# Masking by predicated copies in two tails, query tiles loaded by quads, feed-forward layers 3 and 4 in pairs

### Which function is being tuned?

```python
dots = jnp.einsum('bthd,bsd->bths', qi, ki)
idx_scores = (jax.nn.relu(dots) * wi[:, :, :, None]).sum(axis=2)
causal = jnp.triu(jnp.ones((s, s), dtype=bool), 1)
_, top_idx = jax.lax.top_k(jnp.where(causal[None], -jnp.inf, idx_scores), K)          # K = 128
allow = ...at[..., top_idx].set(True)
scores = jnp.einsum('bthd,bshd->bhts', q, k) / jnp.sqrt(jnp.float32(DK))
attn = jax.nn.softmax(jnp.where(allow[:, None], scores, -jnp.inf), axis=-1)
out = jnp.einsum('bhts,bshd->bthd', attn, v).reshape(b, s, D) @ w_o.T
...
for _ in range(3):                                             # x is layernorm(x + attention)
    h = gelu(out @ w1 + b1); h = gelu(h @ w2 + b2); h = gelu(h @ w3 + b3)    # 256 -> 256 -> 128 -> 64
    tf = sigmoid(h @ w4 + b4)                                                # 64 -> 1
    coupling = 0.1 + adaptive_range * (0.7 * gf + 0.3 * tf - 0.5) * 2.0
    out = out + coupling * twist(out)
```

### What was edited?

- In steps 16 to 19 half of the pairs, in steps 32 to 35 three of four, get no mask matmul. VectorE writes 0 to the hidden places of `prob` after the exponential, by a predicated copy whose predicate is the transposed mask (now of positive sign). V's matmuls run two blocks behind the scores there, and `prob` has six places in place of four.
- The loads of the next query tile are split by quads of heads, each issued once the last step that reads that quad has its scores; a maximum waits for its own quad alone. The reload of V waits in two halves around it.
- Feed-forward layers 3 and 4 take two chunks at a time: layer 3 writes two halves of the partitions of one bank, one activation takes both, layer 4 reads the two halves of the rows into two banks. Two banks, not three, are left for the transposes.

```diff
+    def tail(self, u):
+        return u >= NT and u % NT < GT
+    def lag(self, u):
+        return 2 if self.tail(u) else 1
+    def by_vector(self, u, j, p):
+        return self.tail(u) and (2 * j + p) % 4 in ((1, 2, 3) if u >= NTB else (1, 3))
...
-                def load_q(g):
+                def load_q(g, quad):
+                    heads = slice(quad * QUAD, (quad + 1) * QUAD)
                     for r, part in enumerate(Q_SLOTS):
...
-                    if a and a[1] == NQ - 1:
-                        if a[0] + 2 < NGB:
-                            sp.wait_ge(pv_done, chunks[u + 1])
-                            load_q(a[0] + 2)
+                    if a and a[0] + 2 < NGB:
+                        sp.wait_ge(filled["exp"], scored(u, st.blocks(a[0]) - 1))
+                        load_q(a[0] + 2, a[1])
...
+                def clear_hidden(u, j, p):
+                    g, _ = st.attend(u)
+                    c0 = max(0, j - GT * (g % NG)) * P
+                    dve.wait_ge(taken["exp"], st.slot[("exp", u, j, p)][1])
+                    hidden = maskT[g % 2][:, j, c0:GW].bitcast(mybir.dt.uint8).unsqueeze(1).to_broadcast([P, 2, GW - c0])
+                    dve.copy_predicated(prob_at(u, j, p)[:, :, c0:GW], hidden,
+                                        nothing[:, 0:1].unsqueeze(2).to_broadcast([P, 2, GW - c0])).then_inc(cleared, 1)
...
-                        pe.matmul(r[:, a, c0:GW], keys(g, h, j * P, P), Q99[g % 2][:, h, c0:GW], start=True, stop=False)
-                        mm = pe.matmul(r[:, a, c0:GW], hide[:], maskT[g % 2][:, j, c0:GW], start=False, stop=True)
+                        later = st.by_vector(u, j, p)
+                        mm = pe.matmul(r[:, a, c0:GW], keys(g, h, j * P, P), Q99[g % 2][:, h, c0:GW], start=True, stop=later)
+                        if not later:
+                            mm = pe.matmul(r[:, a, c0:GW], hide[:], maskT[g % 2][:, j, c0:GW], start=False, stop=True)
...
-                    if p == 1 and j >= 1:
-                        values(u, j - 1)
+                    if p == 1 and j >= st.lag(u):
+                        values(u, j - st.lag(u))
...
+                    if t == 0 and h % QUAD == 0 and k == 0:
+                        pe.wait_ge(q_in[g % 2][h // QUAD], 16 * len(Q_SLOTS) * (g // 2 + 1))
...
-        spare = (pW[3], pW[5], pW[7])
+        spare = (pW[5], pW[7])
+        z4_bank = (pW[6], pW[3])
...
-                        pe.matmul(pW[4][0:D4, :], w3[:], h2[:, n % 2, :], start=True, stop=True).then_inc(z3, 1)
+                        for e in range(2):
+                            mm = pe.matmul(pW[4][e * D4:(e + 1) * D4, :], w3[:], h2[:, (2 * r + e) % 4, :], start=True, stop=True)
+                        mm.then_inc(z3, 1)
...
-                        pe.matmul(pW[6][:], w4[:], h3[:, n % 2, :], start=True, stop=True).then_inc(z4, 1)
+                        for e in range(2):
+                            pe.matmul(z4_bank[e][:], w4[e * D4:(e + 1) * D4, :], h3[e * D4:(e + 1) * D4, r % 2, :], start=True, stop=True).then_inc(z4, 1)
```

More of the change, by code:

```diff
@@ L552, in attention @@
         best = sb("best", [P, 16], FP32)
-        small = iter(range(24))
-        row = sb("small", [P, 24], FP32)
+        small = iter(range(25))
+        row = sb("small", [P, 25], FP32)
         def columns(n):
@@ L566, in attention @@
         one = columns(1)
+        nothing = columns(1)
         flag = sb("flag", [1, 1], mybir.dt.int32)
@@ L603, in attention @@
         taken = {k: sem(f"{k}_taken") for k in kinds}
-        q_in = [sem(f"q_in{k}") for k in range(2)]
+        q_in = [[sem(f"q_in{k}_{q}") for q in range(NQ)] for k in range(2)]
         qm_in = sem("qm_in")
@@ L607, in attention @@
         x_in, x2_out = sem("xg_in"), sem("x2_out")
-        k_in, k_first, v_in, ki_in = [sem(f"k_in{b}") for b in range(B)], sem("k_first"), sem("v_in"), sem("ki_in")
+        k_in, k_first, v_in, ki_in = [sem(f"k_in{b}") for b in range(B)], sem("k_first"), [sem(f"v_in{k}") for k in range(NG)], sem("ki_in")
         weighted = sem("weighted")
+        cleared = sem("cleared")
         counted, ranged, pool_chain = sem("counted"), sem("ranged"), sem("pool_chain")
@@ L649, in attention, with prob_at @@
             chunks.append(chunks[-1] + (st.blocks(a[0]) if a else 0))
+        cleared_upto, place, freed, clears, recent = {}, {}, {}, 0, {}
+        for u in range(GT, st.n):
+            for j in range(st.blocks(st.attend(u)[0])):
+                for p in range(2):
+                    clears += st.by_vector(u, j, p)
+                    cleared_upto[u, j] = clears
+                    k = min(range(6 if st.tail(u) else 4), key=lambda k: recent.get(k, -1))
+                    place[u, j, p], freed[u, j, p] = k, recent.get(k, -1) // 2 + 1
+                    recent[k] = 2 * (chunks[u] + j) + p
+        def prob_at(u, j, p):
+            k = place[u, j, p]
+            return prob[:, k] if k < 4 else sc[:, k - 4, PW:].rearrange("p (a q) -> p a q", q=GW)
         dots_upto = {}
@@ L660, in _, with load_values @@
                 x2 = x2D.rearrange("(b t p) d -> b p t d", b=B, p=P)
-                def load_q(g):
+                def load_q(g, quad):
+                    heads = slice(quad * QUAD, (quad + 1) * QUAD)
                     for r, part in enumerate(Q_SLOTS):
-                        sp.dma_start(Q99[g % 2][r * DK:(r + 1) * DK, :, :],
-                                     qkD[g // NG][0].rearrange("(h s d) t -> s d h t", s=PARTS, d=DK)[part][:, :, g % NG * GW:(g % NG + 1) * GW]).then_inc(q_in[g % 2], 16)
+                        sp.dma_start(Q99[g % 2][r * DK:(r + 1) * DK, heads, :],
+                                     qkD[g // NG][0].rearrange("(h s d) t -> s d h t", s=PARTS, d=DK)[part][:, heads, g % NG * GW:(g % NG + 1) * GW]).then_inc(q_in[g % 2][quad], 16)
+                def load_values(k):
+                    sp.wait_ge(pv_done, chunks[NT + GT - 1] + GT * (k + 1))
+                    sp.dma_start(V[:, k * GT:(k + 1) * GT, :], vD[:, k * GT:(k + 1) * GT, :]).then_inc(v_in[k], 16)
                 def load_keys(b, k):
@@ L687, in _ @@
                 load_qi(1)
-                load_q(0)
+                for quad in range(NQ):
+                    load_q(0, quad)
                 load_qi(2)
-                load_q(1)
+                for quad in range(NQ):
+                    load_q(1, quad)
                 for u in range(st.n):
@@ L718, in _ @@
                     if u == NT + GT - 1:
-                        for k in range(NG):
-                            sp.wait_ge(pv_done, chunks[u] + GT * (k + 1))
-                            sp.dma_start(V[:, k * GT:(k + 1) * GT, :], vD[:, k * GT:(k + 1) * GT, :]).then_inc(v_in, 16)
-                    if a and a[1] == NQ - 1:
-                        if a[0] + 2 < NGB:
-                            sp.wait_ge(pv_done, chunks[u + 1])
-                            load_q(a[0] + 2)
+                        load_values(0)
+                        load_values(1)
+                    if a and a[0] + 2 < NGB:
+                        sp.wait_ge(filled["exp"], scored(u, st.blocks(a[0]) - 1))
+                        load_q(a[0] + 2, a[1])
+                    if u == NT + GT - 1:
+                        load_values(2)
+                        load_values(3)
                 store(st.n - 1)
@@ L845, in _ @@
                 dve.memset(zero_bias[:], ZERO).then_inc(consts_set, 1)
+                dve.memset(nothing[:], 0.0).then_inc(consts_set, 1)
+                dve.wait_ge(consts_set, 3)
                 dve.memset(last_half[:], 0.5 ** (TRIALS + 1)).then_inc(consts_set, 1)
@@ L866, in _ @@
                                 owed = None
+                        if e[0] == "a" and st.tail(u):
+                            q = 2 * e[1] + e[2] - 2
+                            if q >= 0 and st.by_vector(u, q // 2, q % 2):
+                                clear_hidden(u, q // 2, q % 2)
+                        if e[0] == "end" and st.tail(u):
+                            for p in range(2):
+                                if st.by_vector(u, NT - 1, p):
+                                    clear_hidden(u, NT - 1, p)
                         if e[0] == "m":
@@ L942, in exps @@
                     c0 = max(0, j - GT * (g % NG)) * P
-                    n = chunks[u] + j
                     slot, c = st.slot[("exp", u, j, p)]
                     act.wait_ge(filled["exp"], c)
-                    if p == 0 and n >= 2:
-                        act.wait_ge(pv_done, n - 1)
-                    act.activation(prob[:, (2 * n + p) % 4, :, c0:GW], ring[slot][:, :, c0:GW], ACT.Exp, scale=float(DK) ** -0.5).then_inc(taken["exp"], 1)
+                    if freed[u, j, p]:
+                        act.wait_ge(pv_done, freed[u, j, p])
+                    act.activation(prob_at(u, j, p)[:, :, c0:GW], ring[slot][:, :, c0:GW], ACT.Exp, scale=float(DK) ** -0.5).then_inc(taken["exp"], 1)
                 def quad_out(u):
@@ L961, in mask_out @@
```

(85 more changed lines are left out.)

7 lines of the change are left out of this document (3 added, 4 removed).

### Where does the old version spend its time?

One profiled execution on the slowest core, in us unless ns is written; L12 is line 12 of the kernel. 1 busy time (PEld: TensorE's weight loads), 2 busy tenths in 40 slices (PEclk: granted clock), 3 DMA queues, 4 the chain that ended last, 5 costly groups with the idle time before them and its releaser, 6 DMA issues. The chain is left out here.

```text
span 2304.8 us, 28202 instructions
## 1 busy us (share of the span) xinstructions
PE 1842.9 (80%) x9164; PEld 695.2 (30%) x9164; DVE 1393.7 (60%) x3177; ACT 1543.0 (67%) x2880; POOL 595.8 (26%) x739
## 2 busy tenths in 40 slices
PE   7993467787878887878886777777887889967997
PEld 4661112232223222322222222222222233323333
DVE  6652677867886878512335887788787830006445
ACT  3442888877777886467885887787788546635442
POOL 5662343533343320001112533343430000000000
PEclk9996567889899999989997888998999999988998
DMA  3559420030002000332206021002000000011002
GB/s 123 164 121 157 48 43 3 4 51 3 3 8 42 1 24 1 47 40 26 32 12 112 6 28 25 3 3 28 22 1 1 1 20 1 1 41 53 0 0 73
DMA packets 79270, 78.86 MB, mean 34 GB/s; under 512 B 7905, under 2 KB 75105, under 8 KB 78993
## 3 DMA queue, kind: packets, MB, share of 16 engines
q1 hardware_dynamic: 79120, 77.04, 17.6%
HBM read 47.87 MB, written 28.57 MB: 33 GB/s over the span
## 5 line engine op out<-in xcount | busy, mean ns | idle before, releaser
L806 DVE CUSTOM_DVE_ANT_0 work<-ring,work 128x1024 bf16<-128x1024 f32 (+7 forms) x768 | 670.6, 909 | 280.3 <-PE ring L1150 273.7
L948 ACT ACTIVATE prob<-ring 128x1024 f32<-128x1024 f32 (+3 forms) x640 | 555.1, 890 | 354.0 <-PE ring L1079 352.8
L1078 PE MATMUL ring<-Q,K 99*128 99x512 bf16 (+3 forms) x1280 | 465.5, 372 | 84.8 <-ACT prob L948 42.8
L1150 PE MATMUL ring<-K,Q 96*128 96x512 bf16 (+3 forms) x1264 | 365.3, 380 | 149.6 <-DVE mx L806 45.5
L1079 PE MATMUL ring<-maskT,hide 128*128 128x512 fp8e4 (+3 forms) x1280 | 462.3, 369 | 0.0
L915 POOL TENSOR_TENSOR sc<-sc,relu 128x512 f32<-128x512 f32 (+3 forms) x234 | 262.7, 1123 | 571.2 <-DVE relu L795 345.8
L1094 PE MATMUL pO<-prob,V 128*32 128x512 f32 (+3 forms) x2560 | 317.1, 570 | 19.0 <-ACT prob L948 18.9
L1023 ACT ACTIVATE unread<-sc,small 128x256 fp8e4<-128x256 f32 (+14 forms) x240 | 301.2, 1255 | 7.8
L1150 PEld LDWEIGHTS ring<-K,Q 96*128 96x128 bf16 x1264 | 92.2, 100 | 487.7 <-DVE mx L806 183.9
L1078 PEld LDWEIGHTS ring<-Q,K 99*128 99x128 bf16 x1280 | 130.4, 102 | 351.4 <-ACT prob L948 139.6
L1068 PE MATMUL ring<-kiT,qi_t 64*128 64x512 f32 (+3 forms) x624 | 174.9, 641 | 50.0 <-DMA qi_t<-qi_scratch 26.2
(11 more groups left out here) (159 smaller groups left out, 2169.8 us busy)
## 6 DMA issues: line engine op xcount, KB each, us to landing
qk_parts<-stage SPq DMA_DIRECT2D x16, 768.0 KB, 7.4
K<-qk_parts SPq DMA_DIRECT2D x48, 256.0 KB, 10.8
Q<-qk_parts SPq DMA_DIRECT2D x48, 256.0 KB, 10.7
xn<-x_dram SPq DMA_DIRECT2D x8, 512.0 KB, 7.0
qi_scratch<-qi SPq DMA_DIRECT2D x8, 512.0 KB, 3.1
xg<-x_dram SPq DMA_DIRECT2D x8, 512.0 KB, 4.1
x_scratch<-xg SPq DMA_DIRECT2D x8, 512.0 KB, 2.9
x<-x_scratch SPq DMA_DIRECT2D x8, 512.0 KB, 5.9
```

The costliest lines, as they stand in the source:

```text
L806: dve.tensor_tensor_reduce(out=junk[:, c % 2, 0:w], in0=view(key, w), in1=bias[:, k * PW:k * PW + w], scale=1.0, scalar=-3.0e38, op0=ALU.a ...
L948: act.activation(prob[:, (2 * n + p) % 4, :, c0:GW], ring[slot][:, :, c0:GW], ACT.Exp, scale=float(DK) ** -0.5).then_inc(taken["exp"], 1)
L1078: pe.matmul(r[:, a, c0:GW], keys(g, h, j * P, P), Q99[g % 2][:, h, c0:GW], start=True, stop=False)
L1150: mm = pe.matmul(r[:, c // 512, 0:cw], Q99[g % 2][0:KR, h, t * P:(t + 1) * P], (first_keys[:, h, :] if u == NT else keys(g, h, k * PW + c, ...
```

### What were the times without the change?

| | us |
|---|---|
| median of 3 runs | 2313.41 (2308.7 to 2319.6) |
| the profiled execution, its time | 2306.53 |
| its span | 2304.8 |
| TensorE (PE) busy | 1842.9 (80%) |
| VectorE (DVE) busy | 1393.7 (60%) |
| ScalarE (ACT) busy | 1543.0 (67%) |
| 1100 to 1280 us: PE, DVE, ACT busy | 142.25, 74.38, 134.12 of 180 |
| 1900 to 2050 us: PE, DVE, ACT busy | 146.69, 2.99, 100.38 of 150 |
| 2150 to 2305 us: PE, DVE, ACT busy | 141.42, 76.05, 62.45 of 155 |

### What did the forecast say?

The prediction took PE to set the pace in steps 32 to 35 and, partly, 16 to 19, with query waits and feed-forward PE time besides. Terms 30 + 12 + 18 + 15 = 75 us gave 2238 us, range 2212 to 2272 us.

### Did it help?

The kernel now needs 2.8% less time.

The change made the kernel faster: 2253.39 us against 2316.51 us (medians of 4 runs each), a ratio of 0.9723 with a 95% interval of 0.9691 to 0.9754, so 63 us less. The profiled execution after has a span of 2247.6 us, the one of before 2304.8 us: 57.2 us less.

What follows compares the result with a forecast made beforehand.

Steps and rivals of the forecast that it cites:

- mask matmuls taken off PE in the last four attention steps: Steps 32 to 35: PE sets the pace; three quarters of 46 us of mask matmuls, 35 us, go; 30 us taken.
- Its picture of the end state: Steps 32 to 35 after the change: ACT's exponentials about 115 us against PE's 125 us, the two close.
- The first of the two tails: Steps 16 to 19: half of the masks go, at most 23 us; 12 us taken, as ACT counts there too.
- half of the freed 23 us is PE's path: Steps 16 to 19: ACT counts and DVE finds maxima, so only part of the path is PE's: 12 us.
- Queries by quads: Heads' maxima waited 25.8 us for query loads, up to 11.0 us; first quad loaded steps ahead saves 18 us.
- Layers 3 and 4 in pairs: Feed-forward part: 42.8 us of records run side by side, saving about 21 us, 15 us after deductions.
- what the forecast took off for two transposing banks and a longer drain: Feed-forward part: deduction from about 21 us to 15 us for two transposing banks and a drain one chunk longer.
- The way to end slower: Both tails: 2 us predicated copies make V's matmuls wait, 3 us a block, ending near 2330 us; slower given 0.03.

### Why was the prediction right, and which terms were off?

The forecast was 2238 us (2212 to 2272) with 0.92 for faster; measured were 2253.4 us against 2316.5 us. Direction and range held. The sum was 12 us too large: 75 us forecast, 63 timed, 57 between the two profiles. That it came this close is in part luck: two terms were too large, one fell short, and the largest was right although its count was off. (Attention runs in steps; the first tail is steps 16 to 19, the last tail steps 32 to 35. A step goes over 16 blocks of keys.)

**The main cause of the outcome: mask matmuls taken off PE in the last four attention steps (forecast 30 us, right).** With the change in these steps alone the kernel took 2280.9 us against 2320.8 us (ratio 0.9823, interval 0.9772 to 0.9874), and the four steps 152.3 us against 184.9 us, 32.6 us less, the same as in the full change. With the deeper buffering but every mask still a matmul a step stayed at 42.5 us (42.9 before, 34.7 after). The forecast costed the removed work at 214 ns a matmul of 512 columns, with 48 of them a step and 35 us in all. The trace of before has 52 a step (104 in steps 34 and 35), and 26 full exponentials where the forecast took 24; at 214 ns the matmuls taken out are then worth about 37 us (an estimate), of which 32.6 came. Its picture of the end state was slightly off too: it took a step before for about 40 us and saw PE and ScalarE close to a tie, but a step took 42.9 us, and PE, at 4.37 us for two blocks, still sets the pace, so that most of the freed time came through. The predicated copy, by which VectorE now zeroes the hidden places, takes 1316 ns, not 1.0 us or a little more; at three copies to four exponentials of 1031 ns (3.95 against 4.12 us for two blocks) it still fits, by little.

**The first of the two tails (forecast 12 us, too much).** There the four steps took 248.9 us in the full change against 251.6 us, and in kernels that leave them as before 248.6 to 252.8 us. The step of the argument that half of the freed 23 us is PE's path failed in two ways. First: PE's busy time fell by 23 us there (212.3 to 189.5 us), but ScalarE, with the counting passes of the next tile beside the exponentials, kept its work: in the last two of these steps it was busy for 98.2 of 118.8 us before and for 97.4 of 115.6 us after, while PE fell from 104.8 to 94.5. PE was not alone in setting the pace; that ScalarE is what took its place is read from these busy times, and no run took the counting away. A rival stands beside it: PE's granted clock in these two steps was 0.91 and 0.94 in the two kernels with the copies, and 0.96 to 1.00 in the six without, so part of the freed time may have gone to the clock. The busy shares that the forecast had for this tail were those of 1100 to 1280 us, which reaches past its end at 1203.9 us into the stop of step 20. With the copies in the first tail alone its four steps took 245.0 us, 6.6 us less, and the whole kernel 2311.3 us against 2320.3 us (0.9954 to 0.9992). Second: in the full change 5.9 us went to a wait for keys, which grew from 8.3 to 14.2 us; with the query loads by quads alone it already grew to 11.8 us, and six query loads, needed three steps later, now go out ahead of the keys. The step of this wait, step 17, took 67.9 us before, 63.5 us with the copies alone, 71.2 us with the quads alone and 68.0 us with both: what the copies won there the loads took back.

**Queries by quads (forecast 18 us, too small).** A query tile is now loaded in four parts, each as soon as the old part has been read. The forecast took 18 of the 25.8 us of waits for queries as on the path. Of its largest, 11.0 us at the start of attention, nothing was won: that wait fell to 0.9 us, but PE then waited 9.1 us instead of 0.7 for the index queries, whose load stands behind in the same queue: the 24 smaller query loads took 12.2 us to issue there, the 6 of before 4.0 us, so it was issued at 220.8 us and not at 211.3. Yet step 20 alone fell from 54.8 to 38.9 us, for a wait of 10.6 us: before, the compute engines stood still, and PE's granted clock was 0.62 in the 15 us behind it, where after the change it was 1.00; in the whole step PE's busy time fell from 34.5 to 29.0 us for nearly the same matmuls. The forecast had no term for this. With the quads alone the kernel took 2291.7 us against 2320.8 us, 29 us (ratio 0.9831 to 0.9893); the traces place 14 to 18 us of it in steps 16 to 31 and 2 to 3 in step 8, and where the rest lies stays open.

**Layers 3 and 4 in pairs (forecast 15 us, mis-sized).** The columns or rows of the array do work side by side: a chunk fell from 7.4 to 6.4 us (layer 1 starts at 2199.98 and 2207.39 us before, one chunk, and at 2094.85 and 2107.62 us after, two chunks), as forecast. The Trainium skill's "TensorEngine Tiling (Array Packing)", section "Key Properties", says that tiles can run weight loads and matmuls in parallel; the trace agrees, with four records of layer 3 in 1.08 us where two took 1.07. The failed term is what the forecast took off for two transposing banks and a longer drain: 6 us, and it is about 20 (an estimate: 24 chunks at 1.03 us make 24.6 us, of which 5.1 are left between the profiles). From the first transpose back to the end the time rose from 45.6 to 57.1 us, and the first 32 transposes rose from 6.8 to 9.7 us. With the pairs alone the kernel took 2317.9 us against 2320.8 us (0.9954 to 1.0004), and between the two profiles the part after attention fell by 5.1 us. Two banks without pairs cost 6 us (ratio 1.0012 to 1.0056): 3.6 in that last stretch, and 2.9 in the first 32 transposes, which took 9.7 us there too. So the banks alone are worth the 6 us that the forecast took off, and the other 13 or so (by subtraction) come only with the pairs. How they come is read from the timeline: VectorE's update of a chunk, in front of the additions in VectorE's order, waits for a pair's layer 4, and while the update runs both banks are full and PE waits for up to 3.8 us. No kernel with the order changed, and none with pairs and three banks, was run.

**The way to end slower** (predicated copies of 2 us that make V's matmuls wait for 3 us a block) did not come: 1.3 us a copy, and V's matmuls waited 1.0 us for them in 103 us of the last tail.

The four parts alone add up to more (40 + 9 + 29 + 3 = 81 us by their medians) than the 63 us together; each has an interval of 4 to 12 us on either side.

### What carries over to other kernels?

Work taken off an engine pays nearly in full only in the stretch where that engine sets the pace: the substitution gave 8 of about 9 us a step where PE had nothing but attention, and under 2 of about 6 us a step where ScalarE had counting to do beside it. A load moved earlier in one queue, or split into more loads, delays what stands behind it; list the queue's next issues and who waits for them. When two items are delivered in pairs, look at the end of the pipeline and at the buffers that the pairing takes: the steady gain of 1.0 us a chunk over 24 chunks was mostly given back, more than half of that in the last 57 us. A stall of all engines can cost more than it lasts: look at TensorE's granted clock behind it.

### What was unexpected in the hardware?

Step 20 with a full stop of 11 us in it took 14 to 16 us longer than without: PE's granted clock was 0.62 in the 15 us behind the stop, against 1.00 with work in that place. With nearly the same work, the part up to the end of step 15 took from 952.3 to 963.7 us in the profiles here. Step 11 took 54.1 us in the profile of before, at a mean granted clock of 0.98, and 60.1 us at 0.84 in that of the kernel with feed-forward pairs alone, whose attention is that of before (228 matmul records in both). A difference of 6 us in one step of one profile of this kernel can thus be clock alone.
